# Inverse-transform loop on eight cores: the sum half kept in PSUM, the difference half given to ScalarE and GpSimd

**Profiler page.** The page is one execution under the profiler, slowest core; times in us unless marked ns, Lnnn a source line. Parts: engine busy times, 40 slices in busy tenths (PEclk is TensorE's granted clock), DMA queues, the critical chain, the costliest instruction groups (busy, mean ns, idle before and its releaser), DMA issues.

```text
span 476.6 us, 5856 instructions; the slowest of 8 cores (471.2 to 476.6 us)
## 1 busy us (share of the span) xinstructions
PE 347.7 (73%) x2092; PEld 272.2 (57%) x2092; DVE 360.4 (76%) x714; ACT 290.2 (61%) x467; POOL 125.7 (26%) x110
## 2 busy tenths in 40 slices
PE   1698977767777767771748176767877878879997
PEld 1497756645556555651735153545655646658886
DVE  5566399999999999999888995857556656433533
ACT  3714589996899978999521742384374465453332
POOL 0271443343333334380042329300400000010100
PEclk9989999998899989996859676899899999999999
DMA  7899100000000000000060000000000000000000
GB/s 195 272 303 261 42 1 0 0 2 0 1 1 1 0 0 0 2 0 0 1 185 3 0 1 0 1 0 2 1 1 0 1 2 1 1 1 1 0 23 22
DMA packets 7104, 15.88 MB, mean 33 GB/s; under 512 B 1732, under 2 KB 4324, under 8 KB 6436
## 3 DMA queue, kind: packets, MB, share of 16 engines
q0 software_dynamic: 1856, 7.48, 5.7%
q1 hardware_dynamic: 4644, 7.89, 5.5%
q10 hardware_dynamic: 576, 0.14, 0.2%
HBM read 15.12 MB, written 0.52 MB: 33 GB/s over the span
## 4 chain that ended last, share of the span: by engine, by line
PE 26%; DVE 14%; ACT 4%; issue 3%; DMA 2%; POOL 1%; SPq 0%; ACTq 0%; DVEq 0%; POOLq 0%
PE bank L1457 6%; PE bank L1291 4%; DVE mx L1719 3%; PE bank L1387 3%; PE bank L1346 3%; PE bank L1470 3%; DVE QT L1714 2%; PE bank L1371 2%; DMA src<-in_fside 2%; PE bank L1373 2%; PE bank L1440 1%; PE bank L1332 1%; PE bank L1285 1%; DVE dead L158 1%; DVE MB L1726 1%
## 5 line engine op out<-in xcount | busy, mean ns | idle before, releaser
L527 PE MATMUL bank<-D,Fw 128*128 128x256 f32 x512 | 121.8, 394 | 44.0 <-DVE y L699 24.0
L527 PEld LDWEIGHTS bank<-D,Fw 128*128 128x128 f32 x512 | 98.4, 196 | 67.3 <-POOL Fw L326 38.3
L326 POOL TENSOR_TENSOR Fw<-Fh,wT 128x1024 f32<-128x1024 f32 x32 | 62.0, 1940 | 111.2 <-PE bank L527 98.9
L699 DVE SCALAR_TENSOR_TENSOR y<-bank,q_half,od 128x1024 f32<-128x1024 f32 x64 | 78.9, 1272 | 9.7 <-PE bank L527 9.7
L718 DVE CUSTOM_DVE_ANT_1 y<-y,o 128x1024 f32<-128x1024 f32 x56 | 83.8, 1530 | 0.0
L419 ACT ACTIVATE y<-y 128x1024 f32<-128x1024 f32 x56 | 58.5, 1047 | 16.1 <-DVE so L718 16.1
L414 ACT ACTIVATE y<-y 128x2048 f32<-128x2048 f32 x30 | 57.0, 1900 | 0.7 <-DVE y L699 0.7
L1157 ACT ACTIVATE o<-bank 128x512 f32<-128x512 f32 x64 | 35.8, 593 | 34.8 <-PE bank L1373 33.6
L1719 DVE TENSOR_REDUCE mx<-bank 128x2 f32<-128x512 f32 x64 | 41.4, 684 | 9.4 <-PE bank L1346 8.6
L994 POOL TENSOR_TENSOR rstd<-mse,mhalf 128x2 f32<-128x2 f32 x8 | 6.1, 771 | 146.3 <-DVE mse L1799 71.3
L408 ACT ACTIVATE od<-bank,q_half 128x1024 f32<-128x1024 f32 x32 | 35.1, 1097 | 5.0 <-PE bank L527 5.0
(11 more groups left out here) (274 smaller groups left out, 645.8 us busy)
## 6 DMA issues: line engine op xcount, KB each, us to landing
o<-in_xT SPq DMA_DIRECT2D x3, 1024.0 KB, 12.8
w_gu<-in_gu_wT POOLq DMA_DIRECT2D x1, 2048.0 KB, 15.8
o<-in_xT SPq DMA_DIRECT2D x2, 512.0 KB, 6.8
w_down<-in_down_wT POOLq DMA_DIRECT2D x1, 1024.0 KB, 17.5
w_qkv<-in_qkv_wT POOLq DMA_DIRECT2D x1, 768.0 KB, 6.2
w_min<-in_mha_in_wT POOLq DMA_DIRECT2D x1, 768.0 KB, 7.5
y<-in_film_wT SPq DMA_DIRECT2D x1, 512.0 KB, 13.2
w_gate<-in_gate_wT POOLq DMA_DIRECT2D x1, 512.0 KB, 9.4
```

Source lines behind the costliest of these rows:

```text
L326: nc.gpsimd.tensor_tensor(Fw[:, n % 2], Fh[:].unsqueeze(2).broadcast_to([P, NT, GK, P]), wT[:, :, k0:k0 + GK, b].unsqueeze(3).broadcast_to ...
L527: m = nc.tensor.matmul(banks(n, par)[:, k * C:(k + 1) * C], Fw[:, n % 2, par, k, :], D[:, b, par, :], start=True, stop=True)
L699: v = nc.vector.scalar_tensor_tensor(out=y[:, n % 3, lt, :], in0=banks(n, 0), scalar=q_half[:, 0, b:b + 1], in1=od[:, n % 2, :], op0=ALU.a ...
```

**Old kernel.**

| what | value |
|---|---|
| device time, median of 3 | 480.83 us (479.48 to 491.08) |
| span of the profiled execution, slowest core | 476.6 us |
| spans of the eight cores | 471.2 to 476.6 us |
| first and last `combine` start | 53.92 us, 217.95 us |
| last `add_x` ends | 225.0 us |
| VectorE busy, 60 to 210 us | 150.0 of 150 us |
| ScalarE busy, 150 to 180 us | 26.3 of 30 us |
| GpSimd busy, 150 to 180 us | 10.2 of 30 us |
| TensorE busy, 150 to 180 us, granted clock 0.94 | 20.6 of 30 us |
| one `odd_half` on ScalarE | 1.10 us |
| one group's 16 matmul instructions | 3.69 us |
| absolute value on VectorE, 128x2048 in SBUF | 1.22 us |
| GpSimd's power for the reciprocal deviation | starts at 228.09 us |

**Computes.**

```python
B, C, L = x.shape          # 16, 256, 256 here; KNUM = 8 filters
qfft = jnp.fft.fft(q, axis=-1)[:, None, :]
xfft = jnp.fft.fft(x, axis=-1)
for i in range(KNUM):
    ...
    w = 1.0 - jnp.exp(-jnp.abs(rho) * 0.1)
    vfilt = qfft * (1.0 - w) + xfft * w
    outs.append(jnp.abs(jnp.fft.ifft(vfilt, axis=-1)) + x)
o = jnp.stack(outs, axis=2)
mean = jnp.mean(o, axis=(0, 1, 2))
var = jnp.var(o, axis=(0, 1, 2))
o = (o - mean) * jax.lax.rsqrt(var + BN_EPS) * gamma + beta
scores = jnp.einsum('bl,bckl->bck', q, o)
attn = jax.nn.softmax(scores, axis=-1)
return jnp.einsum('bck,bckl->bcl', attn, o)
```

**Patch.** The difference half stays in SBUF: VectorE forms it first, ScalarE takes its absolute value and sums it, GpSimd adds `x`, ScalarE squares. The sum half is written back over the even part in PSUM; its absolute value is taken there, by VectorE for two groups of three and by ScalarE for the third, and VectorE adds `x` from PSUM. The sum of `x` over the difference half, which the mean lacks now, is put in once at the end. The even part has three pairs of banks in turn, the odd part one pair. GpSimd's queue now holds `filtered(n + 2)` and `add_x(n)` alternately.

```diff
+            xsum = sb1("xsum", [P, 1])
...
@@ -273,12 +275,17 @@
                 return y[:, n % 3, lt, :]
 
             def abs_on_vector(n):
-                return n % ABS_ON_VECTOR == ABS_ON_VECTOR - 1
-
-            def banks(n, par):
-
-                lo = (n % 2) * 2048 + par * 1024
-                return psum[:, lo:lo + GW]
+                return n % 3 != 2
+
+            def abs_made(n):
+
+                on_vector = [abs_on_vector(i) for i in range(n + 1)]
+                return (abs_dve_ok if on_vector[n] else abs_act_ok), on_vector.count(on_vector[n])
+
+            def even_bank(n):
+                return psum[:, (n % 3) * 1024:(n % 3) * 1024 + GW]
+
+            odd_bank = psum[:, 3072:3072 + GW]
 
             def turned_pair(j):
 
@@ -330,8 +337,22 @@
 
                 pool.wait_ge(late_in, ALL_LATE)
                 pool.wait_ge(wT_sb, 2)
+
+                def add_x(n):
+
+                    b, _ = group(n)
+                    pool.wait_ge(abs_diff_ok, n + 1)
+                    nc.gpsimd.tensor_tensor(
+                        o_place(n, 1).rearrange("p (k c) -> p k c", k=GK),
+                        y[:, n % 3, 1, :].rearrange("p (k c) -> p k c", k=GK),
+                        XT[:, b, 1, :].unsqueeze(1).broadcast_to([P, GK, C]), ALU.add).then_inc(o_pool_ok, 1)
+
+                filtered(0)
+                filtered(1)
                 for n in range(GROUPS):
-                    filtered(n)
+                    if n + 2 < GROUPS:
+                        filtered(n + 2)
+                    add_x(n)
 
 
                 pool.wait_ge(weights_in, 16 * len(layer1))
@@ -403,32 +424,43 @@
                 def odd_half(n):
                     act.wait_ge(odd_ps, n + 1)
                     if n >= 2:
-                        act.wait_ge(y_ok, n - 1)
+                        act.wait_ge(sum_ok, n - 1)
                     b, _ = group(n)
-                    nc.scalar.activation(od[:, n % 2, :], banks(n, 1), ACT.Identity,
+                    nc.scalar.activation(od[:, n % 2, :], odd_bank, ACT.Identity,
                                          bias=q_half[:, 1, b:b + 1]).then_inc(od_ok, 1)
 
-                def magnitude(n):
-                    act.wait_ge(y_ok, n + 1)
-                    flat = y[:, n % 3].rearrange("p t c -> p (t c)")
-                    nc.scalar.activation(flat, flat, ACT.Abs).then_inc(abs_ok, 1)
-
-                def squares(n):
-                    act.wait_ge(o_ok, n + 1)
-                    for lt in range(NT):
-                        a = nc.scalar.activation(y[:, n % 3, lt, :], o_place(n, lt), ACT.Square,
-                                                 accum_out=sq[:, lt, n:n + 1])
-                    a.then_inc(sq_ok, 1)
+                def magnitude_of_difference(n):
+                    act.wait_ge(diff_ok, n + 1)
+                    nc.scalar.activation(y[:, n % 3, 1, :], y[:, n % 3, 1, :], ACT.Abs,
+                                         accum_out=so[:, 1, n:n + 1]).then_inc(abs_diff_ok, 1)
+
+                def magnitude_of_sum(n):
+                    act.wait_ge(sum_ok, n + 1)
+                    nc.scalar.activation(even_bank(n), even_bank(n), ACT.Abs).then_inc(abs_act_ok, 1)
+
+                def squares_of_difference(n):
+                    act.wait_ge(o_pool_ok, n + 1)
+                    nc.scalar.activation(y[:, n % 3, 1, :], o_place(n, 1), ACT.Square,
+                                         accum_out=sq[:, 1, n:n + 1]).then_inc(sq_diff_ok, 1)
+
+                def squares_of_sum(n):
+                    act.wait_ge(o_dve_ok, n + 1)
+                    nc.scalar.activation(y[:, n % 3, 0, :], o_place(n, 0), ACT.Square,
+                                         accum_out=sq[:, 0, n:n + 1]).then_inc(sq_sum_ok, 1)
 
                 odd_half(0)
-                odd_half(1)
-                for n in range(1, GROUPS + 2):
-                    if n <= GROUPS and not abs_on_vector(n - 1):
-                        magnitude(n - 1)
-                    if n >= 2:
-                        squares(n - 2)
+                for n in range(GROUPS):
                     if n + 1 < GROUPS:
                         odd_half(n + 1)
+                    magnitude_of_difference(n)
+                    if n:
+                        squares_of_difference(n - 1)
+                    if not abs_on_vector(n):
+                        magnitude_of_sum(n)
+                    if n:
+                        squares_of_sum(n - 1)
+                squares_of_difference(GROUPS - 1)
+                squares_of_sum(GROUPS - 1)
 
                 for j in [j for j in range(TURNS) if not turned_by_vector(j)]:
                     b, k0, t = turned_pair(j)
@@ -520,13 +552,18 @@
                         pe.wait_ge(D_sb, SPECTRA)
                         pe.wait_ge(wT_sb, 2)
                         pe.wait_ge(film_th, 3)
-                    if n >= 2:
-                        pe.wait_ge(y_ok, n - 1)
-                    for par, done in ((1, odd_ps), (0, even_ps)):
-                        for k in range(GK):
-                            m = nc.tensor.matmul(banks(n, par)[:, k * C:(k + 1) * C], Fw[:, n % 2, par, k, :],
-                                                 D[:, b, par, :], start=True, stop=True)
-                        m.then_inc(done, 1)
+                    if n:
+                        pe.wait_ge(od_ok, n)
+                    for k in range(GK):
+                        m = nc.tensor.matmul(odd_bank[:, k * C:(k + 1) * C], Fw[:, n % 2, 1, k, :],
+                                             D[:, b, 1, :], start=True, stop=True)
+                    m.then_inc(odd_ps, 1)
+                    if n >= 3:
+                        pe.wait_ge(o_dve_ok, n - 2)
+                    for k in range(GK):
+                        m = nc.tensor.matmul(even_bank(n)[:, k * C:(k + 1) * C], Fw[:, n % 2, 0, k, :],
+                                             D[:, b, 0, :], start=True, stop=True)
+                    m.then_inc(even_ps, 1)
 
                 for n in range(GROUPS):
                     inverse(n)
@@ -535,8 +572,8 @@
 
                     b, k0, t = turned_pair(j)
                     if j == 0:
-                        pe.wait_ge(y_ok, GROUPS)
-                        pe.wait_ge(o_ok, GROUPS)
+                        pe.wait_ge(o_dve_ok, GROUPS)
+                        pe.wait_ge(o_pool_ok, GROUPS)
                     if j >= 3:
                         done = turn_dve if turned_by_vector(j - 3) else turn_act
                         pe.wait_ge(done, turned_on(j - 3))
@@ -620,6 +657,7 @@
                 for lt in range(NT):
                     v = nc.vector.tensor_copy(sT8[:, lt], csum[:, lt, :].unsqueeze(1).broadcast_to([P, KN, B]))
                 v.then_inc(s_sb, 1)
+                nc.vector.tensor_reduce(xsum[:], csum[:, 1, :], AX.X, ALU.add)
                 dve.wait_ge(sb_ps, 1)
                 half_k = TAPS // 2
                 nc.vector.tensor_copy(spad[:, half_k:half_k + L], ps[4][:, 0:L]).then_inc(spad_ok, 1)
@@ -694,49 +732,50 @@
                     dve.wait_ge(od_ok, n + 1)
                     dve.wait_ge(even_ps, n + 1)
                     if n >= 3:
-                        dve.wait_ge(sq_ok, n - 2)
-                    for lt, op in enumerate((ALU.add, ALU.subtract)):
-                        v = nc.vector.scalar_tensor_tensor(out=y[:, n % 3, lt, :], in0=banks(n, 0),
-                                                           scalar=q_half[:, 0, b:b + 1], in1=od[:, n % 2, :],
-                                                           op0=ALU.add, op1=op)
-                    v.then_inc(y_ok, 1)
-
-                def magnitude(n):
-                    dve.wait_ge(y_ok, n + 1)
-                    bits = y[:, n % 3].rearrange("p t c -> p (t c)").bitcast(I32)
+                        dve.wait_ge(sq_diff_ok, n - 2)
+                    nc.vector.scalar_tensor_tensor(out=y[:, n % 3, 1, :], in0=even_bank(n),
+                                                   scalar=q_half[:, 0, b:b + 1], in1=od[:, n % 2, :],
+                                                   op0=ALU.add, op1=ALU.subtract).then_inc(diff_ok, 1)
+                    nc.vector.scalar_tensor_tensor(out=even_bank(n), in0=even_bank(n),
+                                                   scalar=q_half[:, 0, b:b + 1], in1=od[:, n % 2, :],
+                                                   op0=ALU.add, op1=ALU.add).then_inc(sum_ok, 1)
+
+                def magnitude_of_sum(n):
+                    dve.wait_ge(sum_ok, n + 1)
+                    bits = even_bank(n).bitcast(I32)
                     nc.vector.tensor_scalar(bits, bits, ALL_BUT_SIGN, None, ALU.bitwise_and).then_inc(abs_dve_ok, 1)
 
                 def add_x(n):
 
                     b, _ = group(n)
-                    on_vector = (n + 1) // ABS_ON_VECTOR
-                    if abs_on_vector(n):
-                        dve.wait_ge(abs_dve_ok, on_vector)
-                    else:
```

(35 more changed lines are left out.)

**After the run.** Change in run time: -4.8%.

The kernel after takes 463.35 us (median of 4, 455.27 to 468.72) against 481.26 us (median of 4) before. The ratio of the undisturbed executions is 0.9524, with a 95% interval of 0.9425 to 0.9624; by this ratio the kernel after takes about 458 us where the one before takes 481.26 us. (In some executions of either kernel the cores of one die are granted a lower TensorE clock and take some per cent longer; the ratio leaves these out.) The profiled execution took 455.27 us with spans of 450.8 to 453.5 us by core, against 471.2 to 476.6 us before.

The account below looks back on a forecast made before the run. VectorE and ScalarE, alternating by group as the longer, were to bound the loop at 4.6 us a group, saving 24 us; the late power gave back about 4 us, net 20 us, so 461 us, range 454 to 472.

Parts of the forecast that it names:

- VectorE is the limit before, with no idle time: Loop before: VectorE busy without a gap, 5.35 us a group from two combines of 1.27 us and two adds averaging 1.51 us.
- An add out of PSUM takes about 1.2 us and is not stretched: Loop after: VectorE's one remaining add of x reads PSUM and takes about 1.2 us, expected unstretched.
- The absolute value costs VectorE 1.22 us in PSUM: Loop after: VectorE's absolute value of the sum half, two groups of three, priced at the 1.22 us copy out of PSUM.
- VectorE needs 4.45 us and ScalarE 4.5 us a group, and 4.6 us together: Loop after: the two engines alternate by group in which is longer, so a group was taken as 4.6 us.
- ScalarE's term: Loop after: odd half 1.0 us, three passes of 1.04 us and a third of one more, 4.5 us a group.
- VectorE's term: Loop after: two combines 2.45 us, one PSUM add about 1.2 us and 0.8 us more, 4.45 us a group.
- GpSimd's add of x costs what its product costs: Loop after: GpSimd has 1.91 us twice, 3.8 us a group.
- The late power gives back 4 us: Behind the loop: 8.5 us of weight scaling, starting about 2 us before VectorE ends, delay the deviation's power by about 4 us.
- The way to the other side: Loop after: busy GpSimd holds VectorE and is stretched, about 5.5 us a group, 490 us; slower by over 2%: 0.04.

**Why the prediction was right.**

The forecast was 461 us in a range of 454 to 472, from a gain of 24 us in the loop less 4 us behind it. The kernel took 463.35 us as a median, and 0.952 of the time before by the undisturbed executions, about 458 us, which is a gain of 23 us where 20 us were forecast.

**The main cause.** VectorE set the pace of the loop, and its adds of x, which read two SBUF operands, were held, that is made to wait, when they began while GpSimd's product was running: 2.3 us instead of 1.2 us for an add that began 0.7 us into it. The change lets VectorE's remaining add read one operand from PSUM, where it is not held, and gives the other add to GpSimd. The loop fell from 168.1 to 171.6 us to 145.0 us. The kernel before, with GpSimd's product cut to one column in 128 and nothing taken from VectorE, had a loop of 154.4 us: 14 to 17 us of the 23 to 27 us were the hold alone, about 60%. The kernel after, changed so that the absolute value is written to SBUF and VectorE's add reads it there instead of in PSUM, with the same passes on every engine, had a loop of 165.4 to 166.2 us: at least 20 us, most of the gain, goes away, as GpSimd is now busy for 94% of the loop. So the PSUM operand is what makes the move of work to GpSimd pay. The two shares are of different baselines and are not to be added.

- *VectorE is the limit before, with no idle time.* Right. It was busy for 150.0 of 150 us.
- *An add out of PSUM takes about 1.2 us and is not stretched.* Right, and it carried the result: 1.21 us in each group, beside a GpSimd that was hardly ever idle. The Trainium skill, page "SBUF — State Buffer", section "Who interferes with whom", has it that a VectorE instruction with two SBUF inputs contends with a GpSimd instruction that reads SBUF, that one with at most one SBUF input outside the two-port modes does not, and that the ports the two share are an exclusive lock. The traces agree: an add that began 1.25 us before the end of a GpSimd instruction took 2.32 us from SBUF, and one that ran across two such instructions took 1.22 us from PSUM.
- *The absolute value costs VectorE 1.22 us in PSUM for 1024 columns, though it took 1.22 us for 2048 in SBUF.* Right: 1227 ns. The Trainium skill, page "VectorE: DVE Perf Modes", section "Why PSUM operands drop a tier", says that fp32 runs at the single rate once an operand is in PSUM. The two rows are passes over 32-bit integers and show the same: half the columns in the same time.
- *VectorE needs 4.45 us and ScalarE 4.5 us a group, and 4.6 us together.* Right in the sum, as a group took 4.53 us, and in ScalarE's term: it is now the busiest, 29.6 of 30 us. VectorE's term was too high: it is busy 28.4 of 30 us, about 4.3 us a group, as the sum counted parts of the drains that overlap the next instruction. Once in three groups, behind the one whose absolute values ScalarE takes alone, VectorE waits 0.7 us for the matmuls, and ScalarE waits 0.2 us for them too; they began as soon as GpSimd's product was there.
- *GpSimd's add of x costs what its product costs, 1.91 us, so 3.8 us a group.* Wrong by 0.46 us: the add takes 2.37 us, and a group 4.28 us of GpSimd. It cost little, as that still fits in 4.53 us: the margin is 0.25 us and not 0.7 us, and what ScalarE waits behind GpSimd's product is 0.2 us in three groups. The Trainium skill, page "GPSIMD Engine Reference", section "Elementwise — side-by-side cycle accounting", gives 4497 ns for an fp32 add over 2048 columns. Half of it, an estimate of 2.25 us, would have been nearer than the product's row.
- *The late power gives back 4 us.* The mechanism was right and the size was off: it was 2.8 us. Two terms were wrong in opposite directions, and it is luck that the sum came out nearer than they did. The scaling was priced at the 8.5 us that it took in the old loop, but there it ran beside VectorE's adds from SBUF and was held itself (its first step took 2.96 us there and 0.93 us here); on its own it takes 5.0 us. And it was taken to begin 2 us before VectorE's end, but it began 0.3 us after it. Putting the power ahead of it shortened the stretch behind the loop from 11.2 us to 8.9 to 9.8 us.
- *The way to the other side: GpSimd, busy over 80% of the loop, holds VectorE and is held itself, and a group takes 5.5 us.* This didn't happen only because of the operand in PSUM. With the operand in SBUF it did, to a somewhat smaller size: 5.17 us a group, the adds at 1.94 us and the product at 2.89 us. The combines, which have one operand in PSUM, were not held in either (1.27 to 1.28 us).

The step that was too coarse is the account of the gain. The forecast took it as one pass less, and a shorter mean for the other. It didn't say that the hold was the larger part. It named the loss from a busy GpSimd only as a risk, and not as something that the place of one operand decides.

**What to carry to other kernels.**

Before work goes from VectorE to GpSimd, look at the operands of what stays on VectorE. Here an add with both inputs in SBUF was held by GpSimd's product and by its add, and held the product in turn, so that the two engines' times nearly added up (5.17 us of 5.42 us). One operand left in PSUM took that away, worth 20 us on a loop of 145 us. A mean far above the median of the same shape (1507 against 1214 ns) is the sign to look for, and a duration from a stretch where two engines hold each other is no price for the same work elsewhere.

**What the runs showed that was not expected.**

- The hold goes both ways, already in the kernel before: there GpSimd's scaling of the weight took 8.5 us instead of 5.0 us beside VectorE's adds. With VectorE's add reading SBUF in the kernel after, GpSimd's product took 2.89 us instead of 1.91 us.
- The moment at which the two meet matters, and not only how much they work. With the difference half's add of x put back on VectorE, six cores took 6.1 to 6.2 us a group, with that add held in 23 to 26 of 32 groups, and two took 5.7 us, with 9 and 10 held: the same program on the same chip.
- VectorE can write its result back over its PSUM operand at no cost that shows: 1282 ns against 1277 ns into SBUF.
- GpSimd's two elementwise operations of the same shape differ: the product of two broadcast operands takes 1.91 us, the add of a plain and a broadcast one 2.37 us. Whether the operation or the operands make the difference was not tried.
